# Layer norm for the second mixer's gate, made tile by tile inside the mixture's loop

## What was changed

The mixture's loops on VectorE and POOL are written out for all eight tiles. VectorE makes the statistics of tile t-1 in step 4 of tile t and aggregates them in step 5. POOL makes the reciprocal deviation for tiles 0 to 3, 4 to 6 and 7, as three parts, and does the normalising that VectorE did: tiles 0 to 3 between its operations of the mixture's tiles 5 and 6, tiles 4 to 6 between its last two sums, tile 7 after the last sum. ScalarE's first SiLU reads even tiles and waits for seven tiles of `Z`, its second for eight. TensorE's filler is 5 matmuls in place of 13. The other edits shift a semaphore's count (one more signal of `ln_rstd`).

```diff
--- before.py
+++ after.py
@@ -305,7 +305,7 @@
 
         def ln_apply(dve, k):
             for half in range(2):
-                dve.wait_ge(S("ln_rstd"), 2 * k + half + 1)
+                dve.wait_ge(S("ln_rstd"), 2 * k + half + 1 + (k > 2))
                 for t in range(4 * half, 4 * half + 4):
                     nc.vector.tensor_scalar(ln_out(k, t), X[:, t, :], mv[:, t, 0:1], rstd[:, t:t + 1],
                                             ALU.subtract, ALU.mult).then_inc(S("z_done"), 1)
@@ -316,6 +316,29 @@
                 pool.wait_ge(S("ln_mv"), NT * k + 4 * half + 4)
                 link(nc.gpsimd.tensor_scalar(vpe[:, at], mv[:, at, 1], LN_EPS, None, ALU.add))
                 nc.gpsimd.tensor_tensor(rstd[:, at], vpe[:, at], col("mhalf")[:, at], ALU.pow).then_inc(S("ln_rstd"), 1)
+
+        MID = ((0, 4), (4, 7), (7, 8))
+
+        def mid_stats(dve, link, t):
+            dve.wait_ge(S("x_done"), t + 1)
+            nc.vector.bn_stats(stats[:, t, :], X[:, t, :]).then_inc(S("dve_chain"), 1)
+            link.count += 1
+
+        def mid_aggregate(dve, link, t):
+            dve.wait_ge(S("dve_chain"), link.count)
+            nc.vector.bn_aggr(mv[:, t, :], stats[:, t, :]).then_inc(S("ln_mv"), 1)
+
+        def mid_deviation(pool, link, part):
+            first, end = MID[part]
+            pool.wait_ge(S("ln_mv"), 2 * NT + end)
+            link(nc.gpsimd.tensor_scalar(vpe[:, first:end], mv[:, first:end, 1], LN_EPS, None, ALU.add))
+            nc.gpsimd.tensor_tensor(rstd[:, first:end], vpe[:, first:end], col("mhalf")[:, first:end],
+                                    ALU.pow).then_inc(S("ln_rstd"), 1)
+
+        def mid_normalise(pool, part, t):
+            pool.wait_ge(S("ln_rstd"), 4 + part + 1)
+            nc.gpsimd.tensor_scalar(Z[:, t, :], X[:, t, :], mv[:, t, 0:1], rstd[:, t:t + 1], ALU.subtract,
+                                    ALU.mult).then_inc(S("z_done"), 1)
 
         def stay_busy(bank, n):
 
@@ -619,10 +642,10 @@
 
         def mamba_tail_scalar(act, l):
             act.wait_ge(S("h_rdy") if l == 0 else S("h1_rdy"), 2 * NSTATE * (l + 1))
-            act.wait_ge(S("z_done"), NT * (2 * l + 1))
             if l == 0:
                 nc.scalar.activation(Aneg, col("alog1").rearrange("p (t n) -> p t n", t=2), ACT.Exp).then_inc(S("a_done"), 1)
             for t in range(2):
+                act.wait_ge(S("z_done"), NT * (2 * l + 1) - 1 + t)
                 nc.scalar.activation(dA[:, t, :].rearrange("p (b l) -> p b l", b=BATCH), Z[:, t::2, :],
                                      ACT.Silu).then_inc(S("sz_done"), 1)
 
@@ -826,20 +849,25 @@
                 nc.vector.scalar_tensor_tensor(xv, ps[:, SHARED_Y[half] + t // 2, (t % 2) * DIM:(t % 2 + 1) * DIM],
                                                tanh_g[:, 4:5], xv, ALU.mult, ALU.add).then_inc(S("xs_done"), 1)
 
-        def mixture_gpsimd(pool):
-            def body(t, par):
+        def mixture_gpsimd(pool, link):
+            for t in range(NT):
                 for k in range(4):
                     mamba1_drive(pool, t, k)
                     if k >= 2:
                         mamba1_sum(pool, t, k - 2)
-                    elif not (isinstance(t, int) and t == 0):
+                    elif t:
                         mamba1_sum(pool, t - 1, k + 2)
-
-            def tail(t):
-                mamba1_sum(pool, t, 2)
-                mamba1_sum(pool, t, 3)
-
-            tiles(pool, body, tail)
+                    if (t, k) == (5, 0):
+                        mid_deviation(pool, link, 0)
+                    if 1 <= 4 * (t - 5) + k <= 4:
+                        mid_normalise(pool, 0, 4 * (t - 5) + k - 1)
+            mamba1_sum(pool, NT - 1, 2)
+            mid_deviation(pool, link, 1)
+            for t in range(*MID[1]):
+                mid_normalise(pool, 1, t)
+            mamba1_sum(pool, NT - 1, 3)
+            mid_deviation(pool, link, 2)
+            mid_normalise(pool, 2, NT - 1)
 
         def mixture_tensor(pe):
             gu, dn = ffn_views(0)
@@ -930,7 +958,7 @@
             act.wait_ge(S("cw_done"), 1)
             tiles(act, body, lambda t: evacuate(t, PAIRS - 1))
 
-        def mixture_vector(dve):
+        def mixture_vector(dve, link):
             def hidden(t, j):
                 g = t * PAIRS + j
                 both = ps[:, UBANK[j % 2], :].rearrange("p (e n) -> p e n", e=2)
@@ -942,7 +970,7 @@
 
             def update(t, par):
                 dve.wait_ge(S("y_done"), Y0 + t + 1)
-                xv = X[:, t, :] if isinstance(t, int) else X[:, bass.ds(t, 1), :].rearrange("p o n -> p (o n)")
+                xv = X[:, t, :]
                 nc.vector.scalar_tensor_tensor(xv, ps[:, YBANK[par], 0:DIM], tanh_g[:, 4:5], xv, ALU.mult,
                                                ALU.add).then_inc(S("x_done"), 1)
 
@@ -951,12 +979,19 @@
                     mamba1_scan(dve, t, j)
                     hidden(t, j)
                     mamba1_weigh(dve, t, j)
-                    if j == 2 and begun(t, j, PAIRS):
+                    if t and j == 2:
                         update(t - 1, 1 - par)
+                    if t and j == 4:
+                        mid_stats(dve, link, t - 1)
+                    if t and j == 5:
+                        mid_aggregate(dve, link, t - 1)
 
             dve.wait_ge(S("xs_done"), NT)
-            tiles(dve, body, lambda t: update(t, 1))
-            dve.wait_ge(S("x_done"), NT)
+            for t in range(NT):
+                body(t, t % 2)
+            update(NT - 1, 1)
+            mid_stats(dve, link, NT - 1)
+            mid_aggregate(dve, link, NT - 1)
 
 
         def wide_views(f):
@@ -2053,7 +2088,7 @@
 
         def attn3_out_vector(dve, link):
             scale, shift = tgi[:], inv[:]
-            dve.wait_ge(S("ln_rstd"), 14)
+            dve.wait_ge(S("ln_rstd"), 15)
             link(nc.vector.tensor_scalar(scale, rstd[:], tanh_g[:, 3:4], None, ALU.mult))
             link(nc.vector.scalar_tensor_tensor(shift, mv[:, :, 0], -1.0, scale, ALU.mult, ALU.mult))
             dve.wait_ge(S("zt_tr"), 20)
@@ -2171,8 +2206,7 @@
             mamba0_gpsimd(pool)
             softplus1_gpsimd(pool, link)
             ln_gpsimd(pool, link, 1)
-            mixture_gpsimd(pool)
-            ln_gpsimd(pool, link, 2)
+            mixture_gpsimd(pool, link)
             ln_gpsimd(pool, link, 3)
             wide_gpsimd(pool, link, 1)
             ln_gpsimd(pool, link, 4)
@@ -2200,7 +2234,7 @@
             shared0_tensor(pe)
             mixture_tensor(pe)
             pe.wait_ge(S("x_done"), NT)
-            stay_busy(2, 13)
+            stay_busy(2, 5)
             mamba_tail_tensor(pe, 1)
             stay_busy(3, 4)
             pe.wait_ge(S("xm_done"), 2 * BATCH)
@@ -2247,10 +2281,7 @@
             softplus1_rest(dve)
             dve.wait_ge(S("ld_w0"), 80)
             router_vector(dve, link, 0)
-            mixture_vector(dve)
-            for half in range(2):
-                ln_stats(dve, link, 2, half)
-            ln_apply(dve, 2)
+            mixture_vector(dve, link)
             mamba_tail_vector(dve, link, 1)
             nc.vector.tensor_copy(identb, ident[:]).then_inc(S("identb"), 1)
             ln_apply(dve, 3)
```

## What the kernel has to compute

```python
def _layernorm(x, axis=-1, eps=1e-05):
    m = jnp.mean(x, axis=axis, keepdims=True)
    v = jnp.var(x, axis=axis, keepdims=True)
    return (x - m) / jnp.sqrt(v + eps)

def _moe(x, w, sel, gate_proj, up_proj, down_proj):      # first mixture, 16 experts
    ...
    def body(acc, inp):
        g, u, d, we = inp
        y = jax.nn.silu(x @ g.T) * (x @ u.T) @ d.T
        return (acc + we[:, None] * y, None)
...
def _ssm_forward(hidden_states, z, ...):                 # second mixer; z is its gate
    ...
    def step(state, xs):
        d_t, B_t, C_t, u_t = xs
        dA = jnp.exp(d_t[..., None] * A)
        state = state * dA + (d_t * u_t)[..., None] * B_t[:, None, :]
        y_t = jnp.einsum('ben,bn->be', state, C_t)
        return (state, y_t)
    ...
    y = y + D[None, :, None] * u
    y = y * jax.nn.silu(z)
    return jnp.swapaxes(y, 1, 2)
```

## Baseline

| what | before |
|---|---|
| time, median of 3 (lowest to highest) | 925.41 us (924.95 to 927.92) |
| the profiled execution: its own time / its span | 922.5 us / 920.6 us |
| busy share of the span: PE, DVE, ACT, POOL | 90%, 70%, 48%, 48% |
| chain that ended last, by engine | PE 66%, DVE 16%, issue 6%, POOL 6%, ACT 3% |
| mean granted TensorE clock | 0.927 of full speed |

### Its profile

How to read it: one execution, slowest core, us unless ns; L and a number is a source line. 1 busy time by engine, 2 the same in 40 slices (tenths; PEclk the granted TensorE clock), 3 DMA queues, 4 the chain that set the end, 5 groups by cost and what they waited for, 6 DMA issues and landing times.

```text
span 920.6 us, 12557 instructions
## 1 busy us (share of the span) xinstructions
PE 831.2 (90%) x4270; PEld 529.2 (57%) x4270; DVE 646.9 (70%) x1008; ACT 437.7 (48%) x825; POOL 439.3 (48%) x305
## 2 busy tenths in 40 slices
PE   7987888979999999998998979999996989989992
PEld 3322333336888888875776445555565865646661
DVE  4888999988999999987465556778758384322222
ACT  5752335332777777762555616655545412123330
POOL 3016666782588888862498002525501431613331
PEclk9986889797999999999999959999998997999996
DMA  6431222712122222212001113332135010261114
GB/s 234 168 141 69 71 76 81 326 58 96 47 92 93 92 92 92 92 46 69 18 1 35 56 37 87 97 108 74 53 104 197 1 69 0 87 201 47 47 46 159
DMA packets 28917, 81.86 MB, mean 89 GB/s; under 512 B 3424, under 2 KB 17648, under 8 KB 27472
## 3 DMA queue, kind: packets, MB, share of 16 engines
q1 hardware_dynamic: 26464, 73.38, 23.2%
q0 software_dynamic: 2256, 6.18, 1.9%
q10 hardware_dynamic: 144, 1.57, 0.4%
HBM read 65.77 MB, written 17.35 MB: 90 GB/s over the span
## 4 chain that ended last, share of the span: by engine, by line
PE 66%; DVE 16%; issue 6%; POOL 6%; ACT 3%; DMA 2%; SPq 0%; DVEq 0%; POOLq 0%; ACTq 0%
PE ps L853 12%; PE ps L875 6%; PE ps L1818 5%; PE ps L1442 5%; PE ps L565 4%; PE ps L1822 4%; PE ps L1860 3%; PE ps L995 3%; PE ps L556 3%; PE ps L1339 3%; POOL ZT L1078 2%; PE ps L1461 2%; PE ps L323 2%; PE ps L865 2%; DVE stats L300 2%
## 5 line engine op out<-in xcount | busy, mean ns | idle before, releaser
L853 PE MATMUL ps<-W,ZT 128*128 128x256 f32 x512 | 120.9, 379 | 0.0
L646 POOL TENSOR_TENSOR M<-M 128x1024 f32<-128x1024 f32 x32 | 75.3, 2354 | 85.8 <-DVE M L481 47.4
L1889 ACT ACTIVATE N<-ps 128x512 f32<-128x512 f32 x128 | 69.5, 595 | 77.8 <-PE ps L1822 77.8
L731 POOL TENSOR_TENSOR M<-N,M 128x1024 f32<-128x1024 f32 x32 | 76.3, 2385 | 52.8 <-DMA M<-dbl_scratch 27.2
L853 PEld LDWEIGHTS ps<-W,ZT 128*128 128x128 f32 x512 | 92.4, 190 | 10.0
L1818 PE MATMUL ps<-M,W 32*128 32x256 f32 x512 | 76.9, 434 | 10.9 <-DVE W L1916 5.7
L1910 DVE TENSOR_REDUCE W<-ps 128x4 f32<-128x1024 f32 x64 | 78.1, 1221 | 11.6 <-PE ps L1822 8.3
L701 DVE TENSOR_TENSOR_SCAN ps<-ps,M 128x512 f32<-128x512 f32 x64 | 78.7, 1230 | 6.1
L1822 PE MATMUL ps<-W,M 32*128 32x256 f32 x512 | 82.0, 415 | 0.0
L565 PE MATMUL ps<-M,ident 128*128 128x512 f32 x128 | 74.8, 738 | 7.4 <-DVE M L671 7.4
L662 DVE TENSOR_TENSOR_SCAN M<-ps,M 128x1024 f32<-128x1024 f32 x32 | 73.3, 2290 | 7.6 <-ACT ps L612 3.0
(11 more groups left out here) (305 smaller groups left out, 1738.2 us busy)
## 6 DMA issues: line engine op xcount, KB each, us to landing
M<-dbl_scratch SPq DMA_DIRECT2D x48, 512.0 KB, 3.7
W<-in_gu SPq DMA_DIRECT2D x1, 4800.0 KB, 18.0
W<-in_gu SPq DMA_DIRECT2D x1, 4352.0 KB, 14.1
slot_scratch<-in_slots SPq DMA_DIRECT2D x1, 3999.0 KB, 16.7
att_scratch<-W SPq DMA_DIRECT2D x28, 128.0 KB
M<-slot_scratch SPq DMA_DIRECT2D x3, 1032.0 KB, 9.7
W<-in_gu SPq DMA_DIRECT2D x2, 1536.0 KB, 7.6
W<-in_dn SPq DMA_DIRECT2D x1, 2176.0 KB, 18.9
```

What stands on the lines that cost most here:

```text
L646: nc.gpsimd.tensor_tensor(dBu[:, t, :], du[0][:, t, :], Bb[:, par, :], ALU.mult).then_inc(S("dBu_rdy"), 1)
L731: nc.gpsimd.tensor_tensor(dBu[:, t, :], du[1][:, t, :], Bb[:, par, :], ALU.mult).then_inc(S("dBu1_rdy"), 1)
L853: last = nc.tensor.matmul(ps[:, UBANK[j % 2], e * DIM:(e + 1) * DIM], ZT[:, c, t * P:(t + 1) * P], gu[:, c, 2 * j + e, :], start=(c == 0), ...
```

## A guess before measuring

TensorE paces the loop, a chain of small steps the stretch behind it; 5.7 us less at the transposes, minus 0.3 to 1 us in the loop, is about 5 us less: 920.5 us, range 918.6 to 923.6.

## On the chip

Run time stayed within half a per cent, down by 0.3%.

The changed kernel took 924.49 us (median of 20 runs, 918.36 to 926.77), the kernel before in the same rounds 926.82 us (20 runs, 922.98 to 929.38). The ratio is 0.997 with a 95% interval of 0.9956 to 0.9984; times 926.82 that is 1.5 to 4.1 us less. So it is faster by 0.3%, with about half of the 5 us that were forecast, and 924.49 lies above the forecast's range of 918.6 to 923.6.

The account below looks back on a forecast made before the run.

Parts of the forecast that it names:

- the 5 us that were forecast: Whole kernel: 5.7 us less at the transposes, minus 0.3 to 1 us lost in the loop, about 5 us less.
- a chain of small steps: Last update of `X` to the gated output's transposes: statistics, deviations, normalising, table load, two SiLUs, two products; savings reach the end.
- 0.3 to 1 us: Mixture loop: statistics add about 0.5 us to each tile on VectorE; its idle time absorbs most, losing 0.3 to 1 us.
- 0.7 to 0.95 us for 256: POOL's normalising of one tile, 256 columns, estimated from a tensor_scalar of 1024 columns that took 2.78 us.
- the forecast 413.7: POOL before its last sum: deviations and normalising of tiles 4 to 6 end near 413.7, not 412.96.
- the 5.7 us at the transposes: Behind the mixture: second SiLU and its product bring the transposes to about 420.7 instead of 426.4, 5.7 us less.
- The gap on TensorE: Before the transposes: shorter filler ends near 419.4; the gap of over a microsecond may cost a little clock.

## Review

### Why the prediction was right about the side and wrong about the size

The main cause of the measured outcome is the shorter stretch behind the mixture: from the last update of `X` to the transposes it took 8.31 us instead of 11.93, since one tile of norm stands behind the loop instead of eight, with TensorE's filler cut to fit. These 3.6 us lie inside the measured 1.5 to 4.1 us, and between the first update of `X` and the last layer's shared expert the other two stretches are the same (150.5 us and 344.55 us in both kernels). Three profiles of the kernel before have the stretch at 11.92 to 11.93 us, and three with POOL's steps as changed (the change itself, one with a longer filler, one with VectorE's product put later) at 8.30 to 8.35. The medians differ by 2.3 us, 1.3 less than the stretch; the interval allows that, and no run shows where it would have gone.

- **What bounds the stretch.** The forecast said that a chain of small steps ends it, and that all behind it waits for the transposes. Held: from the transposes to the last layer's shared expert it is 344.55 us in both kernels.
- **What the loop pays.** The forecast took off 0.3 to 1 us for statistics on VectorE and normalising on POOL in the loop. Missed, on the cautious side: first to last update of `X` is 150.5 us in both kernels. VectorE's idle time before the scans, 6.1 us, fell to 5.4.
- **What POOL takes for its new steps.** This is the step that failed. The forecast scaled a tensor_scalar of 1024 columns (2.78 us) to 0.7 to 0.95 us for 256; on the chip one with two per-partition scalars took 1.21 to 1.24 us. The row that was scaled makes one operation on each element, the normalising makes two. The trace of before has a nearer row, of two operations on 768 columns (count, then shortest, median and longest in ns, first and last start in us):

```profile
L1616 POOL TENSOR_SCALAR M<-M x6: 2772/2772/2792, 578.3 to 657.1; 128x768 f32<-128x768 f32 x6
```

  By its columns that gives 0.92 us, still too little. Three normalises, 3.65 us instead of some 2.5, put POOL's last sum at 415.80; less the 1.05 us by which the profile of after is late from the start, that is 414.75 instead of the forecast 413.7, so 1.05 us late by itself. Tile 7's deviation stands behind that sum in POOL's program and waited for it, although its statistics had been ready for 1.5 us. Tile 7's own normalise added some 0.4 us.
- **What the engines do to one another.** The forecast priced POOL's steps as if VectorE did nothing beside them. Tile 7's deviation took 2.0 us instead of 1.4: its power of one column lasted 1.58 us beside VectorE's product, and 0.58 with that product put behind it. That order won nothing, as the normalise beside the product then took 2.29 us instead of 1.24. So 1.05 us (the last sum), 0.6 (the deviation) and 0.4 (tile 7's normalise) make the 2 us by which the 5.7 us at the transposes shrank to 3.6.
- **The gap on TensorE.** The forecast feared that the idle time before the transposes would cost clock. It was longer than forecast, 3.22 us, but the granted clock read 1.00 ahead of it and behind it, and with the filler long enough to leave 0.63 us the kernel took 923.62 us, not told apart from 924.49. With VectorE's product put behind tile 7's deviation, a gap of 3.25 us did bring the clock down to 0.50, but from the transposes to the last layer's shared expert it was 344.6 us, as without that gap's loss of clock.
- **The base.** The forecast took its 5 us off 925.41 us, the median of three runs; 20 runs put the kernel before at 926.82. So 1.4 of the 4.0 us between 920.5 and 924.49 belong to the base, which was the luck of three runs, and 2.6 to the gain. The two profiled executions, 922.5 before and 924.78 after, say slower. The kernel before, profiled twice more, had a wait of 3 us in the last layer and a slower filler behind it, together 4.5 us, that its first profile lacked. The timed runs decide, not those two spans. All profiles of the changed kernel and its variants have that wait; whether the change makes it more frequent was not measured, so a part of the missing 1.3 us may lie there.

That POOL's chain now sets the stretch is shown by taking work from it: with tiles 4 to 6 normalised on VectorE, update to transposes fell to 5.87 us. It is not all gain: the last update then came 1.42 us behind its matmul, as one of VectorE's normalises lasted for as long as POOL's sum ran, so that from the mixture's last matmul to the transposes it was 7.29 us instead of 8.35. With tiles 4 to 7 there, the kernel took 923.88 us, which is not told apart from the change.

### What to carry to other kernels

Price an operation on POOL by a row of the same operation, operands and size; scaling a wide one down by its columns gave two thirds of what the small one took. When work goes to POOL because it is idle, add up its whole queue to the end of the stretch, and look at what VectorE runs beside each step: here three small steps ended only about when a large one of the other engine beside them did, or later, while a fourth pair lost nothing. And profile the kernel before more than once: one profile without a wait that the others show turned the sign of the difference between two spans.

### What the runs showed of the hardware that was not expected

- A power on POOL shrinks less than its columns do: 1.04 us for 128x4, 0.88 for 128x3, 0.57 for 128x1 with no product of VectorE beside it. From these three, an estimate is 0.16 us a column and 0.4 us besides.
- VectorE's product of 1024 columns (1.22 us) and a POOL step lengthened the POOL step by 1 us where both began within 0.1 us (power 0.58 to 1.58, normalise 1.24 to 2.29). Where the normalise had begun 0.38 us earlier, both took their usual time (1.24 and 1.25 us).
- After 1.95 us of idle time TensorE's filler ran at a granted clock of 0.57 (6.22 us instead of 4.56) with tiles 4 to 7 normalised on VectorE; with tiles 4 to 6 alone there the same filler behind 1.94 us of idle time took 4.56 us. After 3.22 us of idle time in after the transposes ran at 1.00; after 3.25 us, with the product put behind tile 7's deviation, the clock fell to 0.50. The length of one idle time alone does not tell whether the clock falls; what does is open.
- In the last layer VectorE's update starts 2.95 to 3.5 us after TensorE's last matmul by the records, in all profiles but the first one of before (0.03 us). The ends of matmuls are modelled in these records, so part of the 3 us may be matmul time; behind it the granted clock of after is 0.50, the lower of the two levels (1.2 GHz), as this row shows (window, us; busy us and count of PE, PEld, DVE, ACT, POOL; granted clock, DMA share, GB/s):

```profile
808.00:810.00 2.00, 1.94 (x3) 0.91 (x4) 0.01 (x1) 0.00 (x0) 0.00 (x0) 0.50 1.08 362
```
